# Issuing the transposed scores ahead of the scores for the maxima in every slot of a banded-attention kernel

## What was changed

The two items change places within each slot. No item is added, removed or moved to another slot.

```diff
     for s in range(first, last):
+        u, p = divmod(s, 5)
+        if 0 <= u < NU:
+            order.append(("T", u, p))
         u, p = divmod(s + 7, 5)
         if u < NU:
             order.append(("S", u, p))
-        u, p = divmod(s, 5)
-        if 0 <= u < NU:
-            order.append(("T", u, p))
         u, r = divmod(s - 7, 5)
         if 0 <= u < NU and r < 4:
             order += [("PV", u, 2 * r), ("PV", u, 2 * r + 1)]
```

## The computation

```python
scores = jnp.einsum('bhcqd,bhckd->bhcqk', qc, kc)      # chunks of 256 queries, 768 keys
scores = jnp.where(valid[None, None], scores, -jnp.inf)
probs = jax.nn.softmax(scores, axis=-1)
out = jnp.einsum('bhcqk,bhckd->bhcqd', probs, vc)
...
x = x + _layernorm(attention(_layernorm(x)))
x = x + _layernorm(relu(_layernorm(x) @ W1 + b1) @ W2 + b2)
```

## The kernel as it stood

| | |
|---|---|
| time, median of 3 | 1758.11 us (1756.64 to 1759.68) |
| profiled execution: time; span of the slowest core | 1759.74 us; 1758.2 us |
| TensorE matmul busy | 1661.3 us (94%) |
| VectorE / ScalarE / GpSimd busy | 57% / 41% / 19% |
| TensorE busy, 200 to 400 us and 600 to 700 us | 196.63 of 200 us, 98.58 of 100 us |
| TensorE busy, 700 to 800 us | 91.04 of 100 us |
| S matmuls (L440), busy | 125.9 us |
| T matmuls (L474 and L484), busy | 122.5 and 122.1 us |
| exponential (L782), mean of one | 1022 ns, 320 of them |
| maxima (L658), mean of one | 1215 ns, 256 of them |

### Profiler output for the unedited kernel

How to read it: one execution, slowest core, us unless ns; L and a number is a source line. 1 busy time by engine, 2 the same in 40 slices (tenths; PEclk the granted TensorE clock), 3 DMA queues, 4 the chain that set the end, 5 groups by cost and what they waited for, 6 DMA issues and landing times.

```text
span 1758.2 us, 29659 instructions; the slowest of 8 cores (1750.2 to 1758.2 us)
## 1 busy us (share of the span) xinstructions
PE 1661.3 (94%) x11588; PEld 746.1 (42%) x11588; DVE 1003.3 (57%) x1619; ACT 713.9 (41%) x1010; POOL 333.9 (19%) x374
## 2 busy tenths in 40 slices
PE   3899999998999999988779999999999999999997
PEld 2344444443444444444334444444444444444443
DVE  3567788887888888988252433524435344352322
ACT  4354667675666666666331321313213132131211
POOL 2033344443444443445200000000000000000000
PEclk9899999999999999999989999999999999999999
DMA  9530346374553522256632342333323333233102
GB/s 225 86 90 13 97 67 131 63 100 88 102 116 73 115 55 67 63 155 199 220 134 78 132 108 92 113 83 132 99 93 120 84 132 92 101 117 88 49 0 84
DMA packets 132323, 178.26 MB, mean 101 GB/s; under 512 B 69088, under 2 KB 101984, under 8 KB 129376
## 3 DMA queue, kind: packets, MB, share of 16 engines
q1 hardware_dynamic: 126528, 136.53, 27.1%
q0 software_dynamic: 5664, 39.85, 11.5%
HBM read 133.36 MB, written 67.11 MB: 114 GB/s over the span
## 4 chain that ended last, share of the span: by engine, by line
PE 86%; DVE 6%; DMA 3%; issue 3%; ACT 2%; SPq 0%; DVEq 0%; ACTq 0%
PE ps L585 25%; PE ps L565 24%; PE ps L546 12%; PE ps L538 6%; PE ps L440 5%; PE ps L503 5%; PE ps L474 4%; PE ps L484 3%; DVE neg_sb L658 2%; DMA cl_sb<-ctx 1%; DMA xnT_sb<-xn_sb 1%; PE ps L518 1%; PE ps L463 1%; DVE neg_sb L661 1%; ACT pT_sb L782 1%
## 5 line engine op out<-in xcount | busy, mean ns | idle before, releaser
L565 PE MATMUL ps<-x2T_sb,w_sb 128*128 128x512 bf16 x1952 | 425.2, 381 | 22.9 <-ACT ha_sb L818 22.9
L782 ACT ACTIVATE pT_sb<-ps 128x1024 bf16<-128x1024 f32 x320 | 327.0, 1022 | 221.7 <-PE ps L484 179.2
L859 POOL TENSOR_TENSOR pT_sb<-pT_sb,masks_sb 128x512 bf16<-128x512 bf16 (+1 forms) x320 | 307.7, 962 | 500.8 <-ACT pT_sb L782 500.7
L658 DVE TENSOR_REDUCE neg_sb<-ps 128x2 f32<-128x1024 f32 x256 | 311.0, 1215 | 92.7 <-PE ps L440 92.4
L565 PEld LDWEIGHTS ps<-x2T_sb,w_sb 128*128 128x128 bf16 x1952 | 191.5, 98 | 255.3 <-ACT ha_sb L818 23.4
L585 PE MATMUL ps<-w2a_sb,hb_sb 128*128 128x512 bf16 x1024 | 226.2, 379 | 0.0
L719 DVE TENSOR_TENSOR f_sb<-ps,b_sb 128x1024 f32<-128x1024 f32 x32 | 39.2, 1224 | 302.2 <-PE ps L585 302.2
L546 PE MATMUL ps<-xnT_sb,wk_sb 128*128 128x512 bf16 x576 | 150.7, 389 | 5.1 <-ACT kT_sb L793 1.7
L538 PE MATMUL ps<-wv_sb,xnT_sb 128*128 128x512 bf16 x576 | 148.5, 385 | 6.8 <-DMA xnT_sb<-xn_sb 4.9
L585 PEld LDWEIGHTS ps<-w2a_sb,hb_sb 128*128 128x128 bf16 x1024 | 100.2, 98 | 120.9
L546 PE MATMUL ps<-xnT_sb,wq_sb 128*128 128x512 bf16 (+1 forms) x576 | 133.4, 358 | 8.3 <-DVE v_sb L690 0.8
(11 more groups left out here) (82 smaller groups left out, 1477.6 us busy)
## 6 DMA issues: line engine op xcount, KB each, us to landing
x_sb<-x SPq DMA_DIRECT2D x64, 512.0 KB, 4.9
ctx<-cx_sb SPq DMA_DIRECT2D x64, 256.0 KB, 2.4
cl_sb<-ctx SPq DMA_DIRECT2D x32, 512.0 KB, 5.5
x<-x_sb SPq DMA_DIRECT2D x32, 512.0 KB, 3.0
xo_sb<-x SPq DMA_DIRECT2D x32, 512.0 KB, 3.9
o<-f_sb SPq DMA_DIRECT2D x32, 512.0 KB, 2.9
w1b<-w POOLq DMA_DIRECT2D x8, 1024.0 KB, 10.1
w2b<-w POOLq DMA_DIRECT2D x8, 1024.0 KB, 9.3
```

The costliest lines, as they stand in the source:

```text
L565: mm = pe.matmul(ps_h[n % 4], w1[:, ci * 1024 + e8 * 128:ci * 1024 + e8 * 128 + 128], x2T[:, e8 * 512:e8 * 512 + 512], start=(e8 == 0), st ...
L658: v.reduce_max(nb[:, 2 * p:2 * p + 2], ps_S.rearrange("p (h k) -> p h k", h=2), axis=AX, negate=True)._wait_ge(s_S, pair_no(u, p)).then_in ...
L782: a.activation(pT[u % 2][:, 1024 * p:1024 * p + 1024], ps_T, ACT.Exp)._wait_ge(s_T, pair_no(u, p)).then_inc(s_ex, 1)
L859: g.tensor_tensor(part, part, mask, op=ALU.mult)._wait_ge(s_ex, pair_no(u, p)).then_inc(s_mk, 1)
```

## Expected

The prediction took TensorE to bound the attention stage. It added 13 us for the gap and 3 us for the maxima's chain to 1758 us and took off 6 us saved: 1768 us, 8 times in 10 between 1754 and 1783.

## On the chip

New time over old: 1.015, so slower.

The changed kernel took 1784.35 us (1783.27 to 1786.27) beside 1758.36 us before: a ratio of 1.015, 95% interval 1.0132 to 1.0167, so it is slower by 26 us. The forecast was 1768 us with a range to 1783; the direction was right, the size was not. In some executions the cores of one die show a lower granted clock and take some per cent longer; all times here leave those out, and of one kernel, that with pair 4's maxima put back, this leaves a single execution.

A forecast was written before the change was run, and what follows sets the result against it.

The forecast's parts named there:

- The gap in front of pair 1: After pair 0's slot, transposed scores still wait for the exponential with nothing filling in: about 0.2 us a unit, 13 us lost.
- The saving: TensorE's 9.8 us of waiting for maxima shrinks because scores issued later let VectorE empty a projection first: 6 us saved.
- The chain of the maxima: Before the turning matmuls: in time before, perhaps late with pair 4's scores 0.4 us later; 0.05 us a unit, 3 us.
- the guess: The maxima's chain's last operation, 1.05 us for a tiny tile, is partly waiting that may shrink; the whole delay would be 26 us.

## Looking back

### Why the prediction had the direction and missed the size

The main cause: TensorE works through its list in order, and the change put the item in front that may start later. Once a unit of two heads the transposed scores must wait for an exponential that is late, and the scores for the maxima, which used to run in that wait, now stand behind it. Once a unit the scores that close the chain of the maxima come later; TensorE turns (transposes) these maxima right behind, and that chain had no slack. In most of the 64 units these two cost 0.22 and 0.20 us: a steady unit went from 11.54 to 11.96 us. With the old order put back in the slot of the first loss alone a steady unit took 11.74 us, in that of the second alone 11.76 us, in both 11.54 us, and the time fell from 1784 to about 1775, 1777 and 1765 us. So these two places hold 19 of the 26 us; the other three slots hold some 7.

1. **The gap in front of pair 1 (forecast 13 us): right in kind and in size per unit.** The step was that the exponential of a unit's first pair (pair 0) waits for the probability-value matmuls of its own slot, so that the transposed scores of pair 1 can start no sooner than before, with nothing in front of them. The trace shows TensorE idle for 0.31 us there, and the stretch from the opening of pair 0's slot to pair 1's projection grew from 2.95 to 3.16 us. Putting this slot alone back won 9 us (1784 to about 1775). The forecast took 0.2 us in each of 62 units; not all lose it, for every eighth unit won nothing back (12.30 us in both). Moving the probability-value matmuls one slot earlier let the exponential start 0.75 instead of 1.33 us after its slot opened, and from 220 to 700 us these waits fell from 12.8 to 4.0 us. The time stayed, as other waits remained or took their place, so this run shows the reason for the wait and not its price.

2. **The saving (forecast 6 us): the step that failed most.** It was that TensorE's waits for the maxima would shrink and the time with them. They did shrink, from 9.8 to 2.9 us on core 0 from 60 to 800 us, but that was no gain: the wait moved to the item that now stands in front. From 700 to 900 us on core 3, where most of it stood, the waits for maxima fell from 8.7 to 1.7 us and those of the transposed scores for the exponential rose from 2.9 to 13.6 us. With both costly slots put back and the other three left in the new order, the kernel still took about 1765 us (ratio to the kernel before 1.0039, 1.0025 to 1.0053), so the three cost about 7 us rather than giving 6. On core 3 two places of it are seen in the trace. In one unit of each eight VectorE's layer-norm statistics, queued behind maxima that now come later, ended 0.42 us later and held up the next scores by 0.58 instead of 0.15 us (12.20 beside 11.77 us); in another a layer-norm pass on ScalarE delays an exponential that TensorE now meets first (11.73 beside 11.54 us). Together that is 3 us; another 2 us came in the last 13 units, and the rest was not traced.

3. **The chain of the maxima (forecast 3 us): the other step that failed.** The forecast read that the turning matmuls came in time for TensorE, because the probability-value matmuls ahead of them seemed to end then (529.95 + 0.47 = 530.42 us, against a start at 530.39). That end is modelled. With the projection put right behind them it starts 0.31 us after they do, so TensorE was ready at about 530.26 and already waited about 0.13 us. A chain without slack passes every delay on: the scores came 0.4 us later, the chain won back half of that, and 0.21 us went into each steady unit. The term should have been about 0.2 us a unit and not 0.05; putting this slot back won 8 us in the one execution there is.

4. **Why only half of the delay came through: the guess held.** An operation of 1.05 us on a tiny tile was taken to be partly a wait, and the durations bear that out. Before, it ended at 530.33 us, 0.04 us after GpSimd's mask; after the change it took 0.20 us, and the step two ahead of it took 0.81 us and ended at 525.87, 0.03 us after the mask's end at 525.84. The chain from the end of the last maxima to the end of this operation went from 1.50 to 1.29 us. The Trainium skill, in "SBUF — State Buffer", section "Who interferes with whom", says that a VectorE instruction with two SBUF inputs contends with a GpSimd instruction that reads SBUF, and calls this an exclusive lock. These durations agree with it; no run here took the mask away to test it.

5. **The sum.** Forecast: 13 + 3 - 6 = +10 us. Measured: about 9 us for the gap, 8 for the chain, 7 for the other three slots, and some 2 that these runs leave unassigned, less than their uncertainty: +26 us. Of the 16 us missed, 13 are the saving and 5 the chain; that the gap was priced 4 us too high happened to hide a part. With the chain at 8 us and no saving the sum would have been 1779 us, still inside the range; it was the saving that turned into a cost that took the time past 1783. The last 13 units, in which a slot has less projection work, carried 9 us of the loss, 0.7 us a unit instead of 0.42.

6. **What the turn was costing anyhow.** With the turning matmuls moved behind the slot's projection the changed kernel took about 1762 us (steady unit 11.32 us), and the kernel before, with the same move, about 1746 us (11.16 us). So the turn cost time before the change too, and the new order is the slower one, by 15 us, even with the turn covered.

### What to carry to other kernels

When two independent items share an in-order queue, ask of each what it waits for and when that comes; the one that may start first should stand in front, since what stands behind a waiting item waits too (here 0.42 us in a unit of 11.54). Before calling a start "in time", compare it with the distance from start to start when nothing is waited for, and not with a modelled end. A wait that disappears from the list may only have moved to another item; it is a gain only if the unit's period shrinks: read the period from one repeat of the pattern to the next, in both traces.

### What the runs showed of the hardware

Ten matmuls of 65 columns are listed with 0.47 us, but what follows them starts after 0.31 us when it need not wait (552.60 to 552.91 with the turning matmuls moved, 464.92 to 465.23 in the kernel before). The step from the turning matmuls to the next work was 0.58 us (526.95 - 526.37) where they had waited for VectorE and a projection followed, and 0.32 us (553.77 to 554.09) where they had not and transposed scores followed. With the old order put back in the slot of pair 4's scores for the maxima, where the profile lists no wait for the turn and a projection follows, it was 0.54 us (553.05 to 553.59), so the item that follows seems to matter more than the wait. The profile marks the gap behind a waiting turn as "issue", 0.18 us in the changed kernel's row; several waits of the projection stand in TensorE's program there, which may be why, but no run took this apart.
